# The last attention layer as a software-pipelined stream, and six expert weight buffers instead of three

### What does this kernel compute?

```python
# second part of layer 1: 31 routed experts, the best 3 for each token, 2048 tokens
h = gelu(einsum('bsd,edh->besh', an, re_w1) + re_b1)          # d = 256, h = 256
routed = einsum('bse,besh,ehd->bsd', gates, h, re_w2) + einsum('bse,ed->bsd', gates, re_b2)

# second part of layer 3 (x is already normalised once outside), t = 512, d = 256, 8 heads of 32
for e in range(4):
    xn = _layernorm(x[:, e * 128:(e + 1) * 128, :], norm_w, norm_b)
    m = d // 2 ** e                                            # 256, 128, 64, 32
    xm = xn[..., :m]
    qs.append(einsum('bnm,dm->bnd', xm, q_w[:, :m]) + q_b)     # and k, v likewise
attn = softmax(einsum('bhqd,bhkd->bhqk', q, k) * d ** -0.5)
attn_out = einsum('bhqk,bhkd->bhqd', attn, v)                  # back to (b, t, d)
out_e = einsum('bnm,om->bno', attn_out[:, rows_e, :m], o_w[:m, :m]) + o_b[:m]
result = concatenate(pad(out_e) + x[:, rows_e, :])
```

### Which lines change?

The last layer uses `Stream`: a step is two heads of one query tile, so a batch has 16 steps and the layer 64; projections of batch b + 1 and the output projection of batch b - 1 stand between the steps of batch b, the second normalisation is folded into one set of statistics, the normalisation's scale and bias ride on the copy after the transpose, the bias of v on the copy of the output, and a score matmul contracts over the 32 rows of its own head. The first expert layer gets six weight buffers with a semaphore each, the second keeps three. The zeroing of `sent` is issued in the next block, after that block's weights have landed. The semaphores are cleared by four engines. In the deformable layer two kinds of small jobs are issued one step later.

```diff
             sp.wait_ge(x_in, 16)
-            sp.wait_ge(blank_ready, 1)
-            sp.dma_start(core.sent.rearrange("(j p) d -> p j d", p=P),
-                         core.blank[:].unsqueeze(1).broadcast_to([P, core.sent.shape[0] // P, D])).then_inc(core.cleared, 16)
...
-    def __init__(self, s, nk, steps, first, tail, keys, jobs, probs=6, turned=4, biased=4, by_vector=("proj",), lead=0, copies_first=False):
+    def __init__(self, s, nk, steps, first, tail, keys, jobs, probs=6, turned=4, biased=4, by_vector=("proj",), lead=0, copies_first=False, rows=64):
         self.nk, self.steps, self.first, self.end = nk, steps, first, steps + tail
         self.keys, self.jobs, self.lead, self.copies_first = keys, jobs, lead, copies_first
-        self.deep, self.width = nk // 512, min(nk, 512)
-        self.pairs = 2 // self.deep
+        self.pairs = 2 // (nk // 512)
+        self.rows, self.turns = rows, QT * 64 // rows
+        self.scored, self.maxed, self.exped, self.divided = s.sem("scored"), s.sem("maxed"), s.sem("exped"), s.sem("divided")
...
+        self.scores_used = self.maxed if biased else self.exped
...
-                pe.wait_ge(self.maxed, 2 * (n - self.pairs + 1))
+                pe.wait_ge(self.scores_used, 2 * (n - self.pairs + 1))
...
+            q, at = n * QT // self.turns % QT, n % (self.turns // QT) * 2 * self.rows
             for t in range(NT // 2) if part == 0 else range(NT // 2, NT):
                 for j in range(2):
-                    last = nc.tensor.matmul(self.out[n // QT % 2][64 * j:64 * j + 64, n % QT * P:(n % QT + 1) * P], v(n, j, t),
+                    r = at + j * self.rows
+                    last = nc.tensor.matmul(self.out[n // self.turns % 2][r:r + self.rows, q * P:(q + 1) * P], v(n, j, t),
                                             self.probsT[(2 * n + j) % len(self.probsT)][:, t * P:(t + 1) * P],
                                             start=(t == 0), stop=(t == NT - 1))
...
+            src = self.biased[u % len(self.biased)] if self.biased else self.scores[n % self.pairs * 2 + j]
+            nc.scalar.activation(self.probs[u % len(self.probs)][:, 0:self.keys(n)], src[:, 0:self.keys(n)],
                                  ACT.Exp, bias=self.neg[:, u % 8:u % 8 + 1],
...
+                if not self.biased:
+                    if u >= 8:
+                        dve.wait_ge(self.exped, u - 7)
+                    nc.vector.tensor_reduce(self.neg[:, u % 8:u % 8 + 1], self.scores[n % self.pairs * 2 + j][:], AX, ALU.max,
+                                            negate=True).then_inc(self.maxed, 1)
+                    continue
...
+            if not full:
+                sp.wait_ge(w_in, 48)
+                sp.dma_start(core.sent.rearrange("(j p) d -> p j d", p=P),
+                             core.blank[:].unsqueeze(1).broadcast_to([P, core.sent.shape[0] // P, D])).then_inc(core.cleared, 16)
...
-WB, GB = 3, 8
+GB = 8
+FETCHES = 6
...
-        def settled(u, end):
-
-            return jobs(u) if u < 0 else jobs(u - 1) if 1 <= u <= U else ends if u == end else []
+        def settled(u, end, lag=1):
+
+            return jobs(u) if u < 0 else jobs(u - lag) if lag <= u < U + lag else ends if u == end else []
...
-                if u % UB == 4 and u // UB + 1 < B:
-                    differences(u // UB + 1)
                 if u >= 5 and (u - 5) % NK == NK - 1:
                     portion((u - 5) // NK)
+                if u % UB == 5 and u // UB + 1 < B:
+                    differences(u // UB + 1)
...
 def nested_layer(nc, core, a, gate):
     DH = 32
-    HG = P // DH
     QS = float(D) ** -0.5
-    J_Q, J_K, J_V = 2, 4, 6
-    J_ATT = J_V + QT
-    NJ = J_ATT + QT
+    SPAN, OS = DC * QT * 2, 3
+    steps = B * SPAN
 
     def widths(e):
 
         m = D >> e
         return [(c, min(P, m - c * P)) for c in range((m + P - 1) // P)]
 
+    def jobs(n):
+
+        b, at = n // SPAN + 1, n % SPAN
+        todo = []
+        if 0 <= b < B:
+            todo += [("x", b, c) for c in range(DC) if at == 5 + c]
+            todo += [("k", b, c) for c in range(DC) if at == 7 + c]
+            todo += [("q", b, c) for c in range(DC) if at == 9 + c]
+            todo += [("v", b, h) for h in range(2) if at == 11 + h]
+        if 2 <= b <= B + 1:
+            todo += [("proj", b - 2, e) for e in range(QT) if at == 4 + 3 * e]
+        return todo
+
     with ExitStack() as ctx:
         s = Scope(nc, ctx, "l3n")
-        outer, inner = Norm(s, "outer"), Norm(s, "inner")
-        att = TurnedAttention(s, DH, S)
+        st = Stream(s, S, steps, 5 - SPAN, SPAN, lambda n: S, jobs, probs=8, biased=0, rows=DH)
         w = s.sb("w", [P, 4, DC, D])
-        cols, rows, ones = s.sb("cols", [P, 2, DC]), s.sb("rows", [1, 2, D]), s.sb("ones", [1, P])
-        affine = s.sb("affine", [P, 2, D])
-        z, xn, xnT = s.sb("z", [P, QT, D]), s.sb("xn", [P, QT, D]), s.sb("xnT", [P, DC, S])
-        q_own, kT, v = s.sb("q_own", [P, HG, DC, S]), s.sb("kT", [P, DC, S]), s.sb("v", [P, QT, D])
-        outT = s.sb("outT", [P, DC, S])
-        pj = att.scores
-        w_in, ones_ready, xn_ready = s.sem("w_in"), s.sem("ones"), s.sem("xn")
-        pj_ready, pj_kept = s.sem("pj_ready"), s.sem("pj_kept")
+        cols, bo, ones = s.sb("cols", [P, 5, DC]), s.sb("bo", [1, D]), s.sb("ones", [1, P])
+        xn, xnT = s.sb("xn", [P, QT, D]), s.sb("xnT", [P, DC, S])
+        qT, kT, v = [[s.sb(f"{n}{i}", shape) for i in range(2)] for n, shape in (("q", [P, DC, S]), ("k", [P, DC, S]), ("v", [P, QT, D]))]
+        outT = [s.sb(f"outT{i}", [P, S]) for i in range(OS)]
...
+                elif kind == "v":
+                    for h in range(2):
+                        e = 2 * i + h
+                        parts = widths(e)
+                        for c, r in parts:
+                            last = nc.tensor.matmul(t[:, h * D:(h + 1) * D], xnT[0:r, c, e * P:(e + 1) * P], w[0:r, 2, c, :],
+                                                    start=(c == 0), stop=(c == len(parts) - 1))
+                else:
+                    if i == 0:
+                        pe.wait_ge(st.out_kept, DC * (b + 1))
+                    m = D >> i
+                    for c, r in widths(i):
+                        nc.tensor.matmul(t[:, 0:m], outT[(DC * b + c) % OS][0:r, i * P:(i + 1) * P], w[0:r, 3, c, 0:m],
+                                         start=(c == 0), stop=False)
+                    last = nc.tensor.matmul(t[:, 0:m], ones[:], bo[:, 0:m], start=False, stop=True)
+                return last
+
+            def ready(n):
+                if n % SPAN == 0:
+                    pe.wait_ge(st.kept, st.count(("q", n // SPAN, DC - 1)))
+
+            def values_ready(n):
+                if n % SPAN == 0:
+                    pe.wait_ge(st.kept, st.count(("v", n // SPAN, 1)))
+
+            def rows(n, j):
+                return slice(DH * (n % 2 * 2 + j), DH * (n % 2 * 2 + j + 1))
+
+            pe.wait_ge(w_in, NW)
+            pe.wait_ge(cols_ready, 1)
+            st.tensor(nc, pe, core,
+                      lambda n, j: qT[n // SPAN % 2][rows(n, j), n // (2 * QT) % DC, n // 2 % QT * P:(n // 2 % QT + 1) * P],
+                      lambda n, j: kT[n // SPAN % 2][rows(n, j), n // (2 * QT) % DC, :],
+                      lambda n, j, t: v[n // SPAN % 2][:, t, n // (2 * QT) % DC * P + DH * (n % 2 * 2 + j):n // (2 * QT) % DC * P + DH * (n % 2 * 2 + j + 1)],
+                      ready, values_ready, job)
...
+            def keep(c, out):
+                if c >= OS:
+                    act.wait_ge(st.filled, st.use["proj", (c - OS) // DC, QT - 1] + 1)
+                return nc.scalar.activation(outT[c % OS][:], out[:], ACT.Identity, bias=cols[:, 2, c % DC:c % DC + 1])
+
+            def job(key, t):
+                kind, b, i = key
+                if kind == "x":
+                    if b:
+                        act.wait_ge(st.filled, st.use["v", b - 1, 1] + 1)
+                    return nc.scalar.activation(xnT[:, i, :], t[:], ACT.Identity, bias=cols[:, 4, i:i + 1], scale=cols[:, 3, i:i + 1])
+                if kind == "v":
+                    if b >= 2:
+                        act.wait_ge(st.valued, SPAN * (b - 1))
+                    return nc.scalar.activation(v[b % 2][:, 2 * i:2 * i + 2, :].rearrange("p t d -> p (t d)"), t[:], ACT.Copy)
+                if b >= 2:
+                    act.wait_ge(st.scored, 2 * SPAN * (b - 1))
+                if kind == "q":
+                    return nc.scalar.activation(qT[b % 2][:, i, :], t[:], ACT.Identity, bias=cols[:, 0, i:i + 1], scale=QS)
+                return nc.scalar.activation(kT[b % 2][:, i, :], t[:], ACT.Identity, bias=cols[:, 1, i:i + 1])
...
+            def normalize(b):
+                if b:
+                    dve.wait_ge(st.filled, st.use["x", b - 1, DC - 1] + 1)
+                for q in range(QT):
+                    i = b * QT + q
```

(111 more changed lines are left out.)

43 lines of the change are left out of this document (21 added, 22 removed).

### What did one profiled run look like?

How to read it: one execution, slowest core, us unless ns; L and a number is a source line. 1 busy time by engine, 2 the same in 40 slices (tenths; PEclk the granted TensorE clock), 3 DMA queues, 4 the chain that set the end, 5 groups by cost and what they waited for, 6 DMA issues and landing times. The chain is left out here.

```text
span 4719.1 us, 60282 instructions
## 1 busy us (share of the span) xinstructions
PE 3659.5 (78%) x21518; PEld 2005.2 (42%) x21518; DVE 2633.7 (56%) x5720; ACT 2131.2 (45%) x3846; POOL 657.0 (14%) x431
## 2 busy tenths in 40 slices
PE   5996899958998945661899986688468777776887
PEld 2443334324554534551455555588422222113444
DVE  3661577758777742224566565100269787884554
ACT  3553344525555501110566664122137676664554
POOL 0000100000000005223000000311315444440000
PEclk8997999969999957995999998699779888887887
DMA  4000100010000003662000000377434333340000
GB/s 134 1 1 7 34 1 1 1 37 1 1 1 1 1 7 135 219 215 90 6 6 1 2 1 1 142 274 275 163 99 157 122 137 123 135 141 17 0 0 18
DMA packets 149970, 319.48 MB, mean 68 GB/s; under 512 B 19031, under 2 KB 74120, under 8 KB 144712
## 3 DMA queue, kind: packets, MB, share of 16 engines
q1 hardware_dynamic: 125176, 172.09, 11.0%
q0 software_dynamic: 24528, 143.91, 8.5%
HBM read 277.14 MB, written 38.80 MB: 67 GB/s over the span
## 5 line engine op out<-in xcount | busy, mean ns | idle before, releaser
L2327 PE MATMUL l3x_rb<-l3x_tents,l3x_kv 128*32 128x512 f32 x2560 | 355.7, 658 | 189.7 <-ACT l3x_tents L2419 187.8
L2419 ACT ACTIVATE l3x_tents<-l3x_tents 128x2048 f32<-128x2048 f32 x240 | 454.9, 1916 | 4.6 <-DVE l3x_tents L2493 4.6
L2493 DVE TENSOR_SCALAR l3x_tents<-l3x_ixb,l3x_loc 128x2048 f32<-128x2048 f32 x320 | 418.8, 1356 | 34.7 <-DMA l3x_under<-spots 34.6
L2237 POOL TENSOR_SCALAR l3x_under<-l3x_under,l3x_bounds 128x512 f32<-128x512 f32 x80 | 293.9, 3675 | 354.3 <-DMA l3x_under<-spots 354.3
L482 DVE CUSTOM_DVE_ANT_0 l2x_biased<-l2x_scores,l2x_added 128x1024 f32<-128x1024 f32 x128 | 151.5, 1221 | 217.8 <-PE l2x_scores L394 217.6
L840 ACT ACTIVATE lb_probs<-lb_tb,lb_mcol 128x512 f32<-128x512 f32 x256 | 174.9, 687 | 196.3 <-DVE lb_tb L910 107.7
L894 DVE CUSTOM_DVE_ANT_0 lb_vb<-lb_vb,lb_added 128x512 f32<-128x512 f32 x256 | 176.1, 695 | 100.7 <-PE lb_vb L723 99.1
L2327 PEld LDWEIGHTS l3x_rb<-l3x_tents,l3x_kv 128*32 128x32 f32 x2560 | 63.6, 115 | 394.9 <-ACT l3x_tents L2419 258.5
L890 DVE TENSOR_REDUCE la_tops<-la_vb 128x1 f32<-128x512 f32 x256 | 160.2, 683 | 111.0 <-PE la_vb L723 110.1
L1580 ACT ACTIVATE l2e_hs<-l2e_bank,l2e_w 128x128 f32<-128x128 f32 x312 | 89.0, 368 | 288.0 <-PE l2e_bank L1534 288.0
L446 ACT ACTIVATE l2x_probsT<-l2x_ring 128x512 f32<-128x512 f32 x256 | 139.2, 595 | 151.9 <-PE l2x_ring L407 151.6
(11 more groups left out here) (555 smaller groups left out, 8373.0 us busy)
## 6 DMA issues: line engine op xcount, KB each, us to landing
l3x_ixb<-spots SPq DMA_DIRECT2D x80, 1024.0 KB, 4.8
l3x_under<-spots SPq DMA_DIRECT2D x320, 64.0 KB, 4.3
sent<-core_blank SPq DMA_DIRECT2D x1, 9984.0 KB, 31.7
l1e_xt<-sent SPq DMA_DIRECT2D x78, 128.0 KB, 4.4
made<-l1e_ys SPq DMA_DIRECT2D x78, 128.0 KB, 1.7
l2e_xt<-sent SPq DMA_DIRECT2D x39, 128.0 KB, 8.3
made<-l2e_ys SPq DMA_DIRECT2D x39, 128.0 KB, 1.7
setup_ctx<-in_ctx SPq DMA_DIRECT2D x1, 2048.0 KB, 8.4
```

What stands on the lines that cost most here:

```text
L2237: nc.gpsimd.tensor_scalar(under[u % IB][:], under[u % IB][:], bounds[:, 0:1], bounds[:, 1:2], ALU.max, ALU.min).then_inc(by_under, 1)
L2327: last = nc.tensor.matmul(t[32 * j:32 * (j + 1), :], kv[b % 2][:, n, HG * g + j, :], tents[u % TB][:, n, j, :], start=(n == 0), stop=False)
L2419: nc.scalar.activation(tents[u % TB][:, t].rearrange("p j q -> p (j q)"), tents[u % TB][:, t].rearrange("p j q -> p (j q)"), ACT.Relu).the ...
L2493: nc.vector.tensor_scalar(tents[u % TB][:, t].rearrange("p j q -> p (j q)"), ixb[u % IB][:].rearrange("p j q -> p (j q)"), loc[:, t:t + 1] ...
```

### How fast was the old version?

| | before |
|---|---|
| time, median of 3 | 4729.25 us |
| the profiled execution's own time | 4720.98 us |
| its span in the profile | 4719.1 us |
| busy in the span: PE, DVE, ACT, POOL | 3659.5, 2633.7, 2131.2, 657.0 us |
| granted TensorE clock, mean | 0.875 |
| first matmul of the second block (the weights of which were asked for at 22.3 us) | 50.5 us |
| l1e: loop over the 78 expert tiles | 1844 to 2128 us |
| l1e: idle time of PE before the up-projections, ended by the gather of weights | 104.2 us |
| l3n: from its first weight transfer to the end of the span | 4291.5 to 4719.1 us |

### What was expected?

TensorE was the largest need in the last layer's stream; TensorE or DMA would bind the expert loop. 4729 - 115 - 63 - 22 - 16 = 4513; predicted 4515 us, 8 times in 10 within 4465 to 4580.

### Faster or slower?

Run time went down by 6.0%.

The changed kernel takes 4445.49 us, the median of 4 runs (4436.65 to 4450.33), against 4730.52 us for the kernel before beside it (4 runs). The ratio is 0.9397, with a 95% interval of 0.9377 to 0.9418: 285 us less. The profiled execution of after has a span of 4439.9 us, 279.2 less than that of before (4719.1), at a mean granted clock of 0.893.

What follows compares the result with a forecast made beforehand.

Steps and rivals of the forecast that it cites:

- the last layer: Last layer as a stream: 68 us a batch, 272 in all, plus 40, makes 312 us, 115 saved.
- the expert loop: First expert loop, six buffers: 2.8 us a tile instead of 3.64, 65 saved, 2 lost to gathers ahead of the scatters.
- the zeroing: Start: of TensorE's 29.14 us wait for weights queued behind the 10 MB zeroing, about 22 goes.
- the deformable layer would be unchanged: Deformable layer: taken as unchanged, with no term in the sum.
- 41 us of TensorE: Last layer: TensorE time a batch for the units, with a 32-row score matmul near 0.6 us instead of 1.1.
- the estimate of 68: Last layer: 68 us a batch, from units about 41 and projections about 17 on TensorE, ScalarE about 54.
- the level: Last layer: projections, alone at clock 0.50 before, run at full clock in the stream, adding about 17 us a batch.
- The clearing: Semaphore clearing on four engines: a good half off 8.94 us, three times, about 16 us saved.

### Why was the prediction wrong?

The prediction was 4515 us, 4465 to 4580; the measured time is 4445.49 us, below the range. It had 216 us less, and 285 came. The direction was right, and the three largest terms it named came within about a tenth of their size (115 us forecast for the last layer and 126 measured, 65 and 61 for the expert loop, 22 and 22.5 for the zeroing). The step that failed is the sentence that the deformable layer would be unchanged: this layer alone gave back 65 us. Without them the time would have been about 4510 us, inside the range, but in part by luck: inside the term of the last layer two errors cancelled.

**The main cause of the measured outcome.** Of the 279 us between the two profiled executions, 126 come from the last layer as a stream (427.6 to 301.4 us), 65 from two small reorderings in the deformable layer (785 to 721 us from its first to its last matmul of interpolation weights with keys and values), 61 from the six weight buffers (283.5 to 222.9 us of loop), and 22.5 from the start, where the weights no longer queue behind the 10 MB zeroing. With the kernel before and only the two reorderings, the layer took 720.4 us and the ratio was 0.9872 (60 us less); with the full change but three weight buffers it was 0.9543 instead of 0.9397. The last layer as a whole and the zeroing were not undone in a run; their shares are lengths of stages in the two traces.

**The deformable layer, forecast 0, measured -65 us.** The diff has one argument there (VectorE takes its small jobs two steps after TensorE was given them, not one) and two lines swapped on GpSimd. They were taken for tidying, and the layer's waits were not read, though the trace of before had them. Who waited for whom in that layer, kernel before:

```profile
POOL l3x_qpT L2221 <- PE l3x_jb L2274: 99.6, 3, 35.2
...
DVE core_x L2549 <- PE l3x_jb L2313: 35.0, 12, 6.0
...
DVE l3x_where L2450 <- PE l3x_jb L2282: 24.5, 3, 8.6
DVE l3x_out L2542 <- POOL l3x_vs L2229: 20.3, 2, 10.2
```

VectorE stands for 35.0 and 24.5 us in front of TensorE jobs that are not yet done, and for 20.3 us in front of a product of GpSimd, which itself stands for 99.6 us in front of another TensorE job. In the kernel after, none of the three waits of VectorE is left in this list, and GpSimd's is shorter:

```profile
POOL l3x_qpT L2235 <- PE l3x_jb L2288: 30.2, 3, 12.3
```

VectorE is the busiest engine of this layer (651 of 785 us), and what it makes (the distances) goes to ScalarE, which makes the interpolation weights (tents) of them, and then to TensorE. While it stands in front of TensorE, it makes no distances, so ScalarE and then TensorE run dry a step later: TensorE's wait for tents fell from 187.8 to 141.3 us. 79.8 us of VectorE's idle time went, and 65 us of time. With VectorE taking its small jobs one step after TensorE again, and all else changed, the layer was 41 us longer; with GpSimd's two lines swapped back alone it was 21 us longer. Among kernels with both edits the layer varied by 9 us (720.4 to 729.5), so each of these may be that much smaller.

**The last layer, forecast 115 us saved, measured 126.** The total was near, but by luck: sizes in it were off and cancelled. The 32 units of a batch (a unit is the scores, transposes and values of one head and 128 queries) were to need 41 us of TensorE. The time in which at least one of these three kinds runs is 222.2 us in the trace of after, 56 a batch; before it was 231.5 us, 58 a batch. The scores of a unit came as forecast, 0.59 us instead of 1.11, but the value matmuls, taken as unchanged, went from 34.6 to 81.0 us, 12 us a batch: the kernel before issued four heads side by side and the stream issues two, and a group starts every 109 ns in either. Projections and the rest came as forecast, 17 us a batch. So TensorE needs 69 us a batch (274.5 / 4) where 58 were worked out, and only the 10 us that the estimate of 68 had above its own sum covered it. From the first to the last score matmul 247.3 us pass, 62 a batch, and head and tail take 54 us where 40 were forecast.

That TensorE sets the pace was shown by scoring over all 128 rows, with the number of all instructions kept (the scores are then sums over four heads): TensorE was busy 48.5 us longer, and the layer took 349.0 us instead of 302.8. Bunching all projections at a batch's last step cost 17 us (319.8). So the narrow scores are 46 us of the gain and the spreading, which the change is named after, 17; the remaining 63 were not split by a run. The traces point to the clock. These are the three changes of batch in the kernel before, and then the kernel after from its first to its last score matmul (length; busy PE, PEld, DVE, ACT, POOL; granted clock, DMA share, GB/s):

```profile
4399.70:4444.10 44.40, 31.23 (x83) 20.02 (x83) 13.66 (x43) 12.96 (x23) 0.00 (x0) 0.50 0.00 0
4505.50:4546.50 41.00, 28.58 (x72) 17.80 (x72) 12.57 (x39) 12.67 (x22) 0.00 (x0) 0.50 0.00 0
4607.90:4648.90 41.00, 28.21 (x72) 17.80 (x72) 12.20 (x38) 12.29 (x22) 0.00 (x0) 0.50 0.00 0
```

```profile
4168.97:4416.30 247.33, 244.74 (x1935) 142.72 (x1934) 152.13 (x348) 172.69 (x407) 0.00 (x0) 0.98 0.01 1
```

Before, TensorE was busy 88.0 of these 126.4 us, all at 0.50. At full clock the same instructions would take about half, so some 44 us of the gain are the clock; that is an estimate from these rows, and no run separated it. In the run with bunched projections one batch change fell back to 0.50, and TensorE was busy 12 us longer. The prediction had the level right: it took the projections at full clock.

The Trainium skill, "TensorEngine Tiling (Array Packing)", sections Theoretical Speedup and Key Properties, says that for a small dimension of 32 or less the gain is up to four times and that different tiles can run matmuls in parallel. The trace agrees as far as neighbours exist: with two 32-row score matmuls side by side the scores of a unit cost 0.59 us instead of 1.11, a factor of 1.9, or 1.7 against the 0.99 us that they took with 128 rows in the stream. In the second block of the same kernel, where four are issued together, four take 1.14 us (8 instructions), as long as two take in the stream (1.13 us).

**The expert loop, forecast 65 us saved and 2 lost, measured 61 and 4.** The wait for weights (104.2 us of TensorE's idle time) vanished, and the loop fell from 3.64 to 2.86 us a tile, where 2.8 was forecast. With three buffers again and all else changed it took 285.5 us. What binds it now is not TensorE, at 170 of 223 us, but the arrival of the tokens of a tile (52.4 us of waits, all of TensorE's idle time in the loop), with the DMA share at 0.82; a token tile now lands in a median of 5.6 us instead of 4.4, a weight gather in 6.0 instead of 4.8. The 4 us are the stage ahead of the loop, in which three more gathers stand before the scatters.

**The zeroing, forecast 22 us, measured 22.5.** The first matmul of the second block waits for its weights 6.7 us instead of 29.1. This is read from the two traces alone.

**The clearing, forecast 16 us, measured about 7.** The first clearing, which has the semaphores of all layers so far, gave 6.2 us; the other two 0.5 and 0.7. The forecast multiplied VectorE's wait at the first, 8.9 us, by three, but the list is emptied each time, so the later ones have few semaphores to clear. In the trace of before VectorE waited 2.3 and 4.6 us at the other two; in the kernel after it waits 3.0, 1.3 and 2.5 us.

**The range.** It could hold an error in a named term and had no room for a term of 65 us that was set to zero without a row.

### What carries over to other kernels?

Where a diff moves when an engine takes up a job of another engine, read that layer's waits, however small the edit: here most of what the busiest engine waited for a job of an engine that it feeds was paid in time (65 us for 79.8 us of its idle time), and taking the job up one step later removed the wait. When heads are packed into an array, count the neighbours issued side by side for each kind of matmul: going from four to two more than doubled the cost of the values (34.6 to 81.0 us), while going from one to two nearly halved that of the scores. Where a layer drains between batches, read the granted clock of that stretch as well as its gaps: here it was 0.50 for 126 us. After a prefetch is deepened, look for the next transfer in line: here the tokens, at a share of the DMA engines of 0.82.

### What did the runs show of the hardware that was not expected?

The same code at the same place ran at either of the two clock levels. The output projection that ends the second attention block waits a few microseconds for its input. In the kernel before its four-instruction groups take 2.08 us, in the kernel after 1.13. In each pair below the first line is one group in order of time, the second the windows view of the whole output projection, with the granted clock third from the end; first before, then after:

```profile
961.61 2.08 PE L778 MATMUL lb_vb<-lb_wo,lb_evenT 128*128 128x256 f32 x4
958.50:971.10 12.60, 12.60 (x24) 6.64 (x24) 1.45 (x3) 0.00 (x0) 0.00 (x0) 0.50 0.00 0
```

```profile
936.36 1.13 PE L791 MATMUL lb_vb<-lb_wo,lb_evenT 128*128 128x256 f32 x4
934.70:941.50 6.80, 6.78 (x24) 3.85 (x24) 1.45 (x3) 0.00 (x0) 0.00 (x0) 1.00 0.00 0
```

This is 7 us of the 279, and no edit touches it. Six later kernels were traced. In three the block's end was long, 27.8 to 29.0 us (the full change with three weight buffers, with 128-row scores, and with bunched projections); in the other three it took 22.7 to 22.8 us (the full change with VectorE's lag or GpSimd's order undone, and the kernel before with these two edits alone, whose code there is that of before). The Trainium skill, "TensorE: Matmul & The Clock Gate", Part 1, says that "the default state is throttled, and activity releases the throttle", and that how many matmuls run slow at a kernel's start varies from run to run. These runs agree and show the same far from the start, with a stretch of the same instructions at 2.08 or at 1.13 us.

The second expert loop, which no edit touches, took 333.2 us before and 336 to 340 us in the kernel after and in the four runs that undid, one at a time, VectorE's lag, GpSimd's order, the six buffers and the narrow scores, but 331.0 us in the kernel before with the two edits of the deformable layer alone and 328.9 with the projections bunched. That is a spread of 11 us without an edit; that of the deformable layer, with its new order, was 9 us (720.4 to 729.5), and that of the last layer 1.5 us (301.4 to 302.9 in the four kernels that have it as changed).
